# Two of a group's 32 products by C taken off VectorE and GpSimd: TensorE turns the states, ScalarE scales them

## The chip, the cores and the metric

The kernel runs on the 8 cores of one Trainium2 chip. Each core takes two of the 16 batches and all the weights; the cores exchange nothing. A core has TensorE (PE; its weight loads are shown as PEld), VectorE (DVE), ScalarE (ACT), GpSimd (POOL), SyncE (SP, which here only issues DMAs) and 16 DMA engines. The metric is the device time of the slowest core, in microseconds.

## The reference

`x` is (16, 64, 64, 256) float32. Layer 0 normalises by groups of channels, makes three projections to one column, a softmax over a 4096 x 4096 outer product and a sigmoid gate. Layer 1 is a Mamba block on sequences of 64 steps, and it takes most of the time:

```python
xc, z = split(x @ W_in.T)                       # 2 x 512 channels
xc = silu(conv4(xc) + conv_b)
dt_in, Bm, Cm = split(xc @ W_xproj.T)           # 16, 16, 16 columns
dt = softplus(dt_in @ W_dt.T + b_dt)
h_t = exp(dt_t * A) * h_(t-1) + dt_t * xc_t * B_t    # 512 channels x 16 states
y_t = sum over states of h_t * C_t
out = rms_norm((y + xc * D_skip) * silu(z) @ W_out.T) * ln_w
```

The change is in the last product of the recurrence: the states `h` times `C`, where `C` depends on the token and the state's number and not on the channel, and the sum over the 16 states.

## The kernel before, in words

**Tiling.** A batch's 4096 tokens are 8 groups of 512 tokens (8 sequences of 64). Channels lie on partitions: 512 channels are 4 blocks of 128. A group has 16 states x 4 blocks = 64 units of 128 x 512; two units of one state are a **pair**, so a group is 32 pairs, `w` = 0 to 31. Pairs 0 to 15 are the 16 states of blocks 0 and 1, pairs 16 to 31 those of blocks 2 and 3. A core goes through 16 groups. Groups 0 and 7 of a batch differ: in group 0 there is no output of a group before (`prev`, `outp` false), in group 7 no group to prepare (`proj` false). The other 12 are called middle groups here.

**One pair**, through the engines. ScalarE writes the decays exp(dt A) of pair `w` into PSUM (`hbank[w % 2]`, two slots, L1288), one Exp for each half. GpSimd writes `drive[w % 3]` (three slots, L1383). VectorE scans the pair. Where VectorE also multiplies by C, it scans in place in `hbank` and writes the product to `prod[w % 4]`: in halves (L1601, L1608, L1610), or at full width where something else stands between scan and product (L1628, L1636). Where GpSimd multiplies (pairs of `POOL_PAIRS`), VectorE scans from `hbank` into `prod` at full width (L1628), and GpSimd multiplies in place (L1372), after it has written drive `w + 2`. TensorE adds up the products in `ybank`: 8 transposes for each pair (L903), a step later; the pair of GpSimd comes behind the VectorE pair that follows it.

**The order** is written out by hand; each engine has its own in-order program with semaphores. A step is one pair; `v` = 2w and 2w + 1 are its two half steps. Tables such as `OUT_PE`, `Z_ACT` or `SILU_ACT` say in which half step an engine does a piece of the next group's projections or of the last group's output. Of these the text speaks of:

- ScalarE at step `w` waits until `hbank[w % 2]` is free (the product of pair w - 2 where VectorE makes it, else the scan of pair w - 2), makes the two Exp of pair `w`, and then does what the tables give for `v` = 2w, 2w + 1. At `SILU_ACT = 44` (step 22) it loads the Silu table, applies Silu to the next group's `xc` and loads the Exp table again (L1231 to L969).
- An output tile takes 10 matmul and transpose instructions of TensorE (`OUT_PE`, L851 and L855), square, logarithm and root on ScalarE (`OUT_ACT`, L1247, L1252, L1258), and scale and residual on VectorE (`OUT_DVE`, L1542 and L1548). Four tiles a middle group, on VectorE at pairs 5, 10, 15 and 21.
- VectorE gates `ybank` at pair 16 and pair 0 (L1559), which waits for all sums of the half, and makes `u` at pairs 28 and 31 (L1535).

## Time and profile before

| | us |
|---|---|
| median of 3 runs | 2166.68 (2166.66, 2166.68, 2198.56) |
| the profiled execution, its own time | 2188.28 |
| its span on the slowest core (core 7) | 2186.2 |
| its span on core 0 | 2154.7 |

| engine, core 7 | busy us | share |
|---|---|---|
| VectorE | 2024.3 | 93% |
| GpSimd | 1643.4 | 75% |
| TensorE | 1570.7 | 72% |
| ScalarE | 1514.0 | 69% |

The shares are over the whole span, which has two softmax stretches in it in which TensorE and GpSimd idle. In the stretches of the groups VectorE and GpSimd are both busy over 93% of the time. Busy times are read by groups of instructions, and a stretch by the start of one instruction and the start of the next one on the same engine.

### The profile page before, as it was taken

The page shows a single profiled execution, that of the slowest core. Times are in us where ns is not written, and L with a number is a line of the kernel's source. Part 1 is how long each engine was busy: PE and PEld are TensorE (multiplying, and loading weights), DVE is VectorE, ACT ScalarE, POOL GpSimd, SP SyncE. Part 2 cuts the span into 40 slices and gives each one's busy share as a digit, 9 for nine tenths or more (in the row PEclk, how much of TensorE's full clock was granted, in tenths as well). Part 3 has the DMA queues.
Part 4 walks back from the last instruction along what each step waited for, and adds up shares of the span by engine and source line. Part 5 has one row for each costly group of instructions (what it writes and reads, how often), then busy time and mean ns, then how long its engine had stood idle before and what let it go on. Part 6 is the DMA issues. An engine that isn't in the chain of part 4 may idle for free.

```text
span 2186.2 us, 22358 instructions; the slowest of 8 cores (2154.7 to 2186.2 us)
## 1 busy us (share of the span) xinstructions
PE 1570.7 (72%) x7188; PEld 1085.6 (50%) x7188; DVE 2024.3 (93%) x1893; ACT 1514.0 (69%) x2251; POOL 1643.4 (75%) x756
## 2 busy tenths in 40 slices
PE   7201788989898989897680038878788787879755
...
GB/s 137 20 0 0 35 169 157 163 165 158 164 169 161 169 164 157 166 164 182 206 152 10 0 0 117 158 175 160 168 158 178 165 173 164 171 174 159 176 164 95
DMA packets 170878, 296.39 MB, mean 136 GB/s; under 512 B 20216, under 2 KB 38136, under 8 KB 169992
## 3 DMA queue, kind: packets, MB, share of 16 engines
...
## 4 chain that ended last, share of the span: by engine, by line
DVE 37%; issue 20%; PE 18%; ACT 13%; POOL 9%; DMA 2%; SPq 1%; DVEq 0%; POOLq 0%; ACTq 0%
DVE psum L1601 8%; DVE psum L1628 7%; ACT arena L1114 6%; POOL drive L1383 6%; DVE prod L1628 6%; DVE arena L1465 5%; PE psum L903 5%; DVE prod L1610 4%; DVE prod L1636 2%; POOL prod L1372 2%; PE psum L795 2%; ACT psum L1288 2%; PE psum L896 2%; PE psum L629 1%; PE psum L787 1%
## 5 line engine op out<-in xcount | busy, mean ns | idle before, releaser
L1383 POOL TENSOR_TENSOR drive<-arena 128x1024 f32<-128x1024 f32 x512 | 1197.1, 2367 | 36.4 <-DMA arena<-bc_rows 30.7
L1288 ACT ACTIVATE psum<-arena,amat 128x512 f32<-128x512 f32 x1024 | 664.6, 682 | 306.9 <-DVE prod L1610 202.9
L903 PE MATMUL psum<-ident,prod 128*128 128x128 f32 x4096 | 612.4, 310 | 237.0 <-DVE prod L1610 149.8
L903 PEld LDWEIGHTS psum<-ident,prod 128*128 128x128 f32 x4096 | 543.0, 160 | 397.8 <-DVE prod L1610 239.7
L1601 DVE TENSOR_TENSOR_SCAN psum<-psum,drive 128x512 f32<-128x512 f32 x464 | 540.2, 1210 | 9.1 <-POOL drive L1383 6.6
L1372 POOL TENSOR_TENSOR prod<-prod,arena 128x1024 f32<-128x1024 f32 x176 | 414.9, 2357 | 47.5 <-DVE prod L1628 45.7
L1628 DVE TENSOR_TENSOR_SCAN prod<-psum,drive 128x1024 f32<-128x1024 f32 x176 | 401.3, 2280 | 19.3 <-ACT psum L1288 18.5
L1400 POOL TENSOR_TENSOR xT<-xT,arena 128x512 f32<-128x512 f32 x32 | 39.3, 1268 | 374.9 <-DVE arena L1500 374.9
L1465 DVE CUSTOM_DVE_ANT_0 arena<-arena 128x4096 f32<-128x4096 f32 x64 | 280.8, 4422 | 7.9 <-ACT arena L1114 6.4
L1628 DVE TENSOR_TENSOR_SCAN psum<-psum,drive 128x1024 f32<-128x1024 f32 x104 | 237.8, 2287 | 16.1 <-ACT psum L1288 10.9
L1114 ACT ACTIVATE arena<-arena,nm,x1c 128x4096 f32<-128x4096 f32 x64 | 242.7, 3793 | 11.8 <-DVE num L1465 11.7
L655 PE MATMUL psum<-win,ident 128*128 128x256 f32 x64 | 25.7, 571 | 294.6 <-DVE num L1465 276.1
L795 PE MATMUL psum<-raw,cdiag 128*128 128x512 f32 x448 | 234.2, 654 | 0.0
L655 PEld LDWEIGHTS psum<-win,ident 128*128 128x128 f32 x64 | 18.0, 295 | 298.9 <-issue 142.5
L1608 DVE TENSOR_TENSOR prod<-psum,arena 128x512 f32<-128x512 f32 x232 | 155.7, 671 | 2.3 <-DMA arena<-bc_rows 2.3
L1610 DVE TENSOR_TENSOR prod<-psum,arena 128x512 f32<-128x512 f32 x232 | 156.6, 675 | 0.0
L1636 DVE TENSOR_TENSOR prod<-psum,arena 128x1024 f32<-128x1024 f32 x104 | 126.2, 1213 | 0.3
L795 PEld LDWEIGHTS psum<-raw,cdiag 128*128 128x128 f32 x448 | 85.9, 211 | 70.3 <-issue 70.3
L824 PE MATMUL psum<-win,arena 128*128 128x512 f32 x224 | 117.0, 649 | 1.0 <-DVE osb L1548 1.0
L851 PE MATMUL psum<-wout,arena 128*128 128x256 f32 x448 | 117.3, 409 | 0.0
L787 PE MATMUL psum<-arena,win 128*128 128x512 f32 x224 | 116.5, 647 | 0.0
L851 PEld LDWEIGHTS psum<-wout,arena 128*128 128x128 f32 x448 | 91.4, 208 | 31.0 <-issue 17.9
...
## 6 DMA issues: line engine op xcount, KB each, us to landing
arena<-bc_rows SPq DMA_DIRECT2D x1024, 256.0 KB, 3.8
...
```

Source lines behind the costliest of these rows:

```text
L795: mm = nc.tensor.matmul(seq(pbank[:, 0, :]), cdiag[:, i, tap, :], raw[:, i, :, tap:tap + T], start=(tap == 0), stop=(tap == TAPS - 1))
L851: nc.tensor.matmul(bank[:, 0:C], yg[:, yg_slot(q, k), i * P:(i + 1) * P], wout[:, k, :], start=(k == 0), stop=(k == DK - 1))
L903: last = nc.tensor.matmul(ybank[:, kk, m * P:(m + 1) * P], prod[:, w % SLOTS, kk, m * P:(m + 1) * P], ident[:], start=False, stop=(w % NS ...
L1114: nc.scalar.activation(ee[:, i % 2, :], x0b, ACT.Exp, bias=nm[:, 2, i:i + 1], scale=x1c[:, i:i + 1], accum_out=den[:, i:i + 1]).then_inc(s ...
L1288: nc.scalar.activation(hbank[:, w % 2, kk, :], dt_sb[:, q, k, :], ACT.Exp, scale=amat[:, k, s:s + 1]).then_inc(s_da, 1)
L1372: nc.gpsimd.tensor_tensor(pair, pair, c_sb[:, w % 4:w % 4 + 1, :].to_broadcast([P, 2, GT]), ALU.mult).then_inc(s_pp, 1)
L1383: nc.gpsimd.tensor_tensor(drive[:, (n * PAIRS + w) % DRIVES, :, :], u_sb[:, q, 2 * half:2 * half + 2, :], b_sb[:, w % 4:w % 4 + 1, :].to_b ...
L1465: nc.vector.tensor_tensor_reduce(out=ee[:, i % 2, :], in0=ee[:, i % 2, :], in1=x2b, scale=1.0, scalar=0.0, op0=ALU.mult, op1=ALU.add, accu ...
L1601: nc.vector.tensor_tensor_scan(slot[:, kk, :], slot[:, kk, :], drive[:, (n * PAIRS + w) % DRIVES, kk, :], 0.0, ALU.mult, ALU.add).then_inc ...
L1610: nc.vector.tensor_tensor(prod[:, w % SLOTS, 1, :], slot[:, 1, :], c_sb[:, w % 4, :], ALU.mult).then_inc(s_pr, 1)
L1628: nc.vector.tensor_tensor_scan(wide(state), wide(decay), wide(drive[:, (n * PAIRS + w) % DRIVES, :, :]), 0.0, ALU.mult, ALU.add).then_inc( ...
L1636: nc.vector.tensor_tensor(prod[:, w % SLOTS, :, :], decay, c_sb[:, w % 4:w % 4 + 1, :].to_broadcast([P, 2, GT]), ALU.mult).then_inc(s_pr, 1)
```

## The change

Pairs 9 and 23 of each group become **turned pairs**: neither VectorE nor GpSimd multiplies them by C. `POOL_PAIRS` goes from 11 to 10 entries, and VectorE's products from 21 to 20.

| pair | 9 | 10 | 11 | 12 | 17 | 19 | 20 | 21 | 23 | 24 |
|---|---|---|---|---|---|---|---|---|---|---|
| before | V | G | V | G | G | V | G | V | G | V |
| after | T | V | G | V | G | G | V | G | T | V |

(V VectorE, G GpSimd, T turned; all other pairs are as before.) VectorE scans a turned pair into `prod` at full width. TensorE turns the pair, 8 transposes, into the `hbank` slot whose decays the scan has just used; there tokens lie on partitions, so that C is a column with one number for each partition. ScalarE scales it with 4 activations of 128 x 256 back into `prod`, and only then writes the decays of pair `w + 2` into the slot. TensorE adds the result with 2 matmuls of 512 columns in place of 8 transposes. The columns of C come once a group by 4 transposes of 32 columns and one copy of 128 x 64 (`c_columns`). SyncE no longer loads the C row of a turned pair. The fourth output tile moves from pair 21 to pair 24 on VectorE, and the fourth z block earlier.

```diff
-Z_PE = (14, 24, 34, 46)
+Z_PE = (14, 24, 34, 38)
+CT_PE = 54
+CT_ACT = 54
...
-OUT_PE = (8, 18, 28, 38)
+OUT_PE = (8, 18, 28, 44)
...
-RT_ACT = (46, 60)
+RT_ACT = (48, 60)
...
-Z_ACT = (16, 26, 36, 48)
+Z_ACT = (16, 26, 36, 40)
...
-OUT_ACT = (10, 20, 30, 40)
-OUT_DVE = (5, 10, 15, 21)
+OUT_ACT = (10, 20, 30, 46)
+OUT_DVE = (5, 10, 15, 24)
...
-POOL_PAIRS = (1, 4, 7, 10, 12, 14, 17, 20, 23, 26, 29)
+POOL_PAIRS = (1, 4, 7, 11, 14, 17, 19, 21, 26, 29)
+TURNED_PAIRS = (9, 23)
 NP = len(POOL_PAIRS)
-ND = PAIRS - NP
+NTU = len(TURNED_PAIRS)
+ND = PAIRS - NP - NTU
...
+            def turn_states(n, w):
+
+                pe.wait_ge(s_h, n * PAIRS + (w + 1 + H_CREDIT))
+                for m in range(GTILES):
+                    for kk in range(2):
+                        last = nc.tensor.transpose(wide(hbank[:, w % 2, :, :])[:, (2 * m + kk) * P:(2 * m + kk + 1) * P],
+                                                   prod[:, w % SLOTS, kk, m * P:(m + 1) * P], ident[:])
+                last.then_inc(s_tu, 1)
+
+            def add_turned_states(n, w):
+
+                pe.wait_ge(s_ts, GTILES * (n * NTU + turned_pairs(w + 1)))
+                states = wide(prod[:, w % SLOTS, :, :]).rearrange("p (m k e) -> p k m e", m=GTILES, k=2)
+                for kk in range(2):
+                    last = nc.tensor.matmul(ybank[:, kk, :].rearrange("p (m e) -> p m e", m=GTILES), ident[:],
+                                            states[:, kk, :, :], start=False, stop=(w % NS == NS - 1),
+                                            skip_group_check=True)
+                last.then_inc(s_sum, 1)
...
                     for v in (2 * w, 2 * w + 1):
+                        if v % 2 and turned_pair(w - 1):
+                            turn_states(n, w - 1)
                         if proj:
                             project(v, n + 1, 1 - q, outp)
...
+            def turned_times_c(n, q, w):
+
+                act.wait_ge(s_tu, n * NTU + turned_pairs(w + 1))
+                if turned_pairs(w + 1) == 1:
+                    act.wait_ge(s_ct, n + 1)
+                turned = wide(hbank[:, w % 2, :, :])
+                states = wide(prod[:, w % SLOTS, :, :])
+                for m in range(GTILES):
+                    nc.scalar.activation(states[:, m * 2 * P:(m + 1) * 2 * P], turned[:, m * 2 * P:(m + 1) * 2 * P],
+                                         ACT.Copy, scale=c_cols[:, q, m, w % NS:w % NS + 1]).then_inc(s_ts, 1)
...
-                    if by_pool(w - 2):
+                    if turned_pair(w - 2):
+                        turned_times_c(n, q, w - 2)
+                    elif by_pool(w - 2):
                         act.wait_ge(s_h, n * PAIRS + (w - 1 + H_CREDIT))
                     else:
                         act.wait_ge(s_pr, n * ND + (dve_prods(w - 1) + PROD_CREDIT))
```

What the change moves, at the three places of which the prediction speaks. First VectorE in a middle group, pairs 20 to 24. In a row `hbank` is psum and the C row is arena; the scans are the rows that read drive. Before:

```order
L1628 SCALAR_TENSOR_TENSOR prod<-psum,drive 128x1024
L1628 SCALAR_TENSOR_TENSOR psum<-psum,drive 128x1024
L1542 SCALAR_TENSOR_TENSOR osb<-psum,rms,lnw 128x256
L1636 TENSOR_TENSOR prod<-psum,arena 128x1024
L1548 TENSOR_TENSOR osb<-osb,psum 128x256
L1601 SCALAR_TENSOR_TENSOR psum<-psum,drive 128x512 x2
L1608 TENSOR_TENSOR prod<-psum,arena 128x512
L1610 TENSOR_TENSOR prod<-psum,arena 128x512
L1628 SCALAR_TENSOR_TENSOR prod<-psum,drive 128x1024
L1601 SCALAR_TENSOR_TENSOR psum<-psum,drive 128x512 x2
L1608 TENSOR_TENSOR prod<-psum,arena 128x512
L1610 TENSOR_TENSOR prod<-psum,arena 128x512
```

After:

```order
L1717 SCALAR_TENSOR_TENSOR psum<-psum,drive 128x512 x2
L1724 TENSOR_TENSOR prod<-psum,arena 128x512
L1726 TENSOR_TENSOR prod<-psum,arena 128x512
L1744 SCALAR_TENSOR_TENSOR prod<-psum,drive 128x1024
L1717 SCALAR_TENSOR_TENSOR psum<-psum,drive 128x512 x2
L1724 TENSOR_TENSOR prod<-psum,arena 128x512
L1726 TENSOR_TENSOR prod<-psum,arena 128x512
L1744 SCALAR_TENSOR_TENSOR prod<-psum,drive 128x1024
L1744 SCALAR_TENSOR_TENSOR psum<-psum,drive 128x1024
L1658 SCALAR_TENSOR_TENSOR osb<-psum,rms,lnw 128x256
L1752 TENSOR_TENSOR prod<-psum,arena 128x1024
L1664 TENSOR_TENSOR osb<-osb,psum 128x256
```

Before these are pair 20 (a scan only), 21 with an output tile between scan and product, 22 in halves, 23 (a scan only) and 24 in halves. After they are pair 20 in halves, 21 (a scan only), 22 in halves, 23 (a scan only) and 24 with the output tile.

Second ScalarE, the same steps: Exp rows write psum from `amat`. Before, from the Exp of pairs 21 and 22 to those of pair 24:

```order
L1288 ACTIVATE psum<-arena,amat 128x512 x4
L1231 ACT_TABLE_LOAD
L1231 ACTIVATE arena<-arena 128x1536
L1233 ACTIVATE arena<-psum,cb 128x512
L1235 ACTIVATE lnv<-lnv 128x2
L969 ACT_TABLE_LOAD
L1288 ACTIVATE psum<-arena,amat 128x512 x2
L1225 ACTIVATE arena<-xT,gn,rp 128x512
L1288 ACTIVATE psum<-arena,amat 128x512 x2
```

After, from the Exp of pairs 21 and 22 to those of pairs 25 and 26:

```order
L1404 ACTIVATE psum<-arena,amat 128x512 x4
L1341 ACT_TABLE_LOAD
L1341 ACTIVATE arena<-arena 128x1536
L1343 ACTIVATE arena<-psum,cb 128x512
L1345 ACTIVATE lnv<-lnv 128x2
L1056 ACT_TABLE_LOAD
L1404 ACTIVATE psum<-arena,amat 128x512 x2
L1359 ACTIVATE osb,ssq<-psum 128x256
L1364 ACTIVATE lms<-ssq,eps 128x1
L1370 ACTIVATE rms<-lms 128x1
L1404 ACTIVATE psum<-arena,amat 128x512 x2
L1335 ACTIVATE arena<-xT,gn,rp 128x512
L1272 ACTIVATE prod<-psum,c_cols 128x256 x4
L1404 ACTIVATE psum<-arena,amat 128x512 x4
```

The Silu stands between the Exp of pair 22 and those of pair 23 in both. Square, logarithm and root of the last tile now stand between the Exp of pairs 23 and 24, and the 4 scalings of turned pair 23 ahead of the Exp of pair 25.

Third TensorE around turned pair 9 of the same group. Rows of 8 or 16 with `ident,prod` are sums, two for each pair of GpSimd's; `raw,cdiag` are taps of the convolution. Before, from the sums of pairs 8 and 7:

```order
L903 MATMUL psum<-ident,prod 128x128 x16
L795 MATMUL psum<-raw,cdiag 128x512 x2
L903 MATMUL psum<-ident,prod 128x128 x8
L795 MATMUL psum<-raw,cdiag 128x512 x2
L824 MATMUL psum<-win,arena 128x512 x2
```

After:

```order
L955 MATMUL psum<-ident,prod 128x128 x16
L843 MATMUL psum<-raw,cdiag 128x512
L966 MATMUL psum<-ident,prod 128x128 x8
L843 MATMUL psum<-raw,cdiag 128x512 x3
L955 MATMUL psum<-ident,prod 128x128 x8
L975 MATMUL psum<-prod,ident 128x512 x2
```

One tap stands between the sums of pairs 8 and 7 and the 8 transposes that turn pair 9 (line 966); its sum is the 2 matmuls of line 975, behind the sum of pair 10.

## Rows read from the trace of the kernel before

**Rows 1.** Cores of the profiled execution: span, mean granted TensorE clock.

```profile
core 0: 2154.7 us, clock 0.857
...
core 7: 2186.2 us, clock 0.800
```

**Rows 2.** Core 0: stretch; us; busy PE, PEld, DVE, ACT, POOL; PEclk, DMA, GB/s.

```profile
600.00:700.00 100.00, 80.84 (x414) 55.51 (x413) 99.94 (x96) 72.26 (x116) 97.07 (x45) 0.93 0.55 169
```

**Rows 3.** The same view and stretch, core 7.

```profile
600.00:700.00 100.00, 91.04 (x394) 62.17 (x393) 96.83 (x93) 71.64 (x114) 94.73 (x43) 0.78 0.52 163
```

**Rows 4.** Timeline, VectorE, core 0, pairs 5 to 11: start, us, instructions.

```profile
588.26 2.27 DVE L1628 TENSOR_TENSOR_SCAN psum<-psum,drive 128x1024 f32<-128x1024 f32 x1
...
592.27 2.35 DVE L1601 TENSOR_TENSOR_SCAN psum<-psum,drive 128x512 f32<-128x512 f32 x2
...
595.71 2.29 DVE L1628 TENSOR_TENSOR_SCAN prod<-psum,drive 128x1024 f32<-128x1024 f32 x1
...
601.32 2.34 DVE L1601 TENSOR_TENSOR_SCAN psum<-psum,drive 128x512 f32<-128x512 f32 x2
...
604.75 2.29 DVE L1628 TENSOR_TENSOR_SCAN prod<-psum,drive 128x1024 f32<-128x1024 f32 x1
...
607.78 2.34 DVE L1601 TENSOR_TENSOR_SCAN psum<-psum,drive 128x512 f32<-128x512 f32 x2
```

**Rows 5.** The same, pairs 17, 18, 21, 22, 23 and 26.

```profile
627.68 2.28 DVE L1628 TENSOR_TENSOR_SCAN prod<-psum,drive 128x1024 f32<-128x1024 f32 x1
629.88 2.32 DVE L1601 TENSOR_TENSOR_SCAN psum<-psum,drive 128x512 f32<-128x512 f32 x2
...
638.91 2.28 DVE L1628 TENSOR_TENSOR_SCAN psum<-psum,drive 128x1024 f32<-128x1024 f32 x1
...
642.93 2.34 DVE L1601 TENSOR_TENSOR_SCAN psum<-psum,drive 128x512 f32<-128x512 f32 x2
...
646.45 2.29 DVE L1628 TENSOR_TENSOR_SCAN prod<-psum,drive 128x1024 f32<-128x1024 f32 x1
...
655.50 2.28 DVE L1628 TENSOR_TENSOR_SCAN prod<-psum,drive 128x1024 f32<-128x1024 f32 x1
```

**Rows 6.** Timeline, ScalarE, core 0: an output tile, then the Silu of step 22.

```profile
602.68 0.36 ACT L1247 ACTIVATE sqj<-psum 128x256 f32<-128x256 f32 x1
602.95 0.19 ACT L1247 ACTIVATION_READ_ACCUMULATOR sqj<-psum 128x1 f32 x1
...
603.50 0.20 ACT L1258 ACTIVATE rms<-lms 128x1 f32<-128x1 f32 x1
...
640.36 1.28 ACT L1231 ACT_TABLE_LOAD   x1
...
645.12 1.30 ACT L1288 ACTIVATE psum<-arena,amat 128x512 f32<-128x512 f32 x2
```

**Rows 7.** Groups of instructions, core 7: busy us, mean ns | idle before, releasers.

```profile
L1288 ACT ACTIVATE psum<-arena,amat 128x512 f32<-128x512 f32 x1024 | 664.6, 682 | 306.9 <-DVE prod L1610 202.9 <-DVE prod L1636 52.7 <-DVE prod L1628 47.4
...
L1207 ACT ACTIVATE arena<-psum 128x512 f32<-128x512 f32 x64 | 33.8, 583 | 0.0
...
L1247 ACT ACTIVATE sqj<-psum 128x256 f32<-128x256 f32 x64 | 23.9, 373 | 19.8 <-PE psum L855 14.3 <-PE psum L873 5.5
```

**Rows 8.** Timeline, TensorE, core 0: sums of pairs 8 and 7, then the taps.

```profile
601.46 1.96 PE L903 MATMUL psum<-ident,prod 128*128 128x128 f32 x16 [0.85 <-DVE prod L1610]
603.26 1.88 PE L795 MATMUL psum<-raw,cdiag 128*128 128x512 f32 x4
```

**Rows 9.** Timeline, GpSimd, core 0: drives 17 to 19, product of pair 17.

```profile
623.61 7.00 POOL L1383 TENSOR_TENSOR drive<-arena 128x1024 f32<-128x1024 f32 x3
630.55 2.37 POOL L1372 TENSOR_TENSOR prod<-prod,arena 128x1024 f32<-128x1024 f32 x1
```

**Rows 10.** Timeline, VectorE, core 7: end of pair 8's product.

```profile
618.93 0.68 DVE L1610 TENSOR_TENSOR prod<-psum,arena 128x512 f32<-128x512 f32 x1
```

**Rows 11.** Timeline, TensorE, core 7: sums of pairs 8 and 7.

```profile
620.56 2.27 PE L903 MATMUL psum<-ident,prod 128*128 128x128 f32 x16
```

More of the change, by code:

```diff
@@ L108, with turned_pair, by_vector, turned_pairs @@
 SUM_LAG = 1
-POOL_PAIRS = (1, 4, 7, 10, 12, 14, 17, 20, 23, 26, 29)
+POOL_PAIRS = (1, 4, 7, 11, 14, 17, 19, 21, 26, 29)
+TURNED_PAIRS = (9, 23)
 NP = len(POOL_PAIRS)
-ND = PAIRS - NP
+NTU = len(TURNED_PAIRS)
+ND = PAIRS - NP - NTU
 def by_pool(w):
     return w % PAIRS in POOL_PAIRS
+def turned_pair(w):
+    return w % PAIRS in TURNED_PAIRS
+def by_vector(w):
+    return not by_pool(w) and not turned_pair(w)
+def turned_pairs(w):
+    if w < 0:
+        return turned_pairs(w + PAIRS) - NTU
+    return sum(turned_pair(u) for u in range(w))
+def c_rows(w):
+    return sum(not turned_pair(u) for u in range(w % 4, w + 1, 4))
+C_ROWS = tuple(c_rows(PAIRS - 4 + i) for i in range(4))
 def dve_prods(w):
@@ L125, in dve_prods @@
         return dve_prods(w + PAIRS) - ND
-    return sum(not by_pool(u) for u in range(w))
+    return sum(by_vector(u) for u in range(w))
 def pool_prods(w):
@@ L136, in summed_through @@
 def summed_through(w):
-    return w + 1 + by_pool(w)
+    return w + 1 + (not by_vector(w))
 RC = NG // 2
@@ L395, in build @@
         s_pp = sem("pool_prod_ready")
+        s_tu = sem("states_turned")
+        s_ts = sem("turned_states_times_c")
+        s_ctf = sem("c_columns_full")
+        s_ct = sem("c_columns_ready")
         s_sum = sem("sum_done")
@@ L743, in prologue @@
                     mm.then_inc(s_zf, 1)
+                    if i == 1:
+                        pe.wait_ge(s_ct, n + 1)
                     if i == 2:
@@ L769, in second_bank_free @@
                     pe.wait_ge(s_zd, n * DK + (i + 1))
+                elif kind == "ct":
+                    pe.wait_ge(s_ct, n + 1)
                 else:
@@ L907, in add_states, with c_columns @@
                 last.then_inc(s_sum, 1)
+            def turn_states(n, w):
[13 more added lines that the diff above has]
+                last.then_inc(s_sum, 1)
             def sums(n, w):
-                if not by_pool(w):
+                if by_vector(w):
                     pe.wait_ge(s_pr, n * ND + (dve_prods(w + 1) + PROD_CREDIT))
                     add_states(n, w)
-                    if w % NS and by_pool(w - 1):
+                    for u in (w - 2, w - 1):
+                        if w % NS > 1 and by_pool(u) and (u == w - 1 or turned_pair(w - 1)):
+                            pe.wait_ge(s_pp, n * NP + (pool_prods(u + 1) + POOL_CREDIT))
+                            add_states(n, u)
+                    if w % NS == 1 and by_pool(w - 1):
                         pe.wait_ge(s_pp, n * NP + (pool_prods(w) + POOL_CREDIT))
                         add_states(n, w - 1)
+                    if w % NS and turned_pair(w - 1):
+                        add_turned_states(n, w - 1)
+            def c_columns(bank):
+                for m in range(GTILES):
+                    last = nc.tensor.transpose(bank[:, m * 2 * NS:(m + 1) * 2 * NS], xd[0:2 * NS, m * P:(m + 1) * P],
+                                               ident[0:2 * NS, 0:2 * NS])
+                last.then_inc(s_ctf, 1)
             def step(n, q, proj, outp, following):
@@ L1246, in square @@
                 act.wait_ge(s_of, n * GTILES + (i + 1))
-                nc.scalar.activation(sqj[:], bank[:, 0:C], ACT.Square, accum_out=ssq[:, i:i + 1]).then_inc(s_sq, 1)
+                if i == 0:
+                    act.wait_ge(s_st, n * 32 + STORE_CREDIT)
+                nc.scalar.activation(osb[:, i, :], bank[:, 0:C], ACT.Square, accum_out=ssq[:, i:i + 1]).then_inc(s_sq, 1)
             def log_mean(i, n):
@@ L1614, in step @@
                     half, s = divmod(w, NS)
-                    if not by_pool(w) and not something_between(w):
+                    if by_vector(w) and not something_between(w):
                         pair_in_halves(w)
@@ L1623, in step @@
                     dve.wait_ge(s_db, n * PAIRS + (w + 1 + DRIVE_CREDIT))
-                    if by_pool(w):
+                    if not by_vector(w):
                         dve.wait_ge(s_sum, n * PAIRS + (summed_through(w - SLOTS) + SUM_CREDIT))
                     decay = hbank[:, w % 2, :, :]
-                    state = prod[:, w % SLOTS, :, :] if by_pool(w) else decay
+                    state = decay if by_vector(w) else prod[:, w % SLOTS, :, :]
                     nc.vector.tensor_tensor_scan(wide(state), wide(decay), wide(drive[:, (n * PAIRS + w) % DRIVES, :, :]), 0.0,
@@ L1630, in step @@
                     between(w)
-                    if not by_pool(w):
-                        row_there(dve, s_c, n, w)
+                    if by_vector(w):
+                        c_there(dve, n, w)
                         dve.wait_ge(s_sum, n * PAIRS + (summed_through(w - SLOTS) + SUM_CREDIT))
```

40 lines of the change are left out of this document (33 added, 7 removed).

## The prediction

> **What bounds it now.** I read the view of the cores first. The slowest core, 7, has a span 31.5 us longer than core 0, at a lower mean granted clock of TensorE (0.800 against 0.857) [rows 1]. The busy time by stretches tells the two apart: in 100 us of groups core 0 has VectorE busy for 99.94 us, GpSimd for 97.07, TensorE for 80.84 at a granted clock of 0.93 [rows 2]; core 7 has VectorE 96.83, TensorE 91.04 at 0.78 [rows 3]. Both stretches lie between TensorE's two levels, 1.2 and 2.4 GHz. So VectorE is the bound, GpSimd has some 3% of air, and TensorE costs VectorE something only at the lower clock. What VectorE loses or gains in a group is the change in time.
>
> The timeline of VectorE on core 0 gives prices from start to start. A pair in halves: 592.27 to 595.71, 3.44 us. A full pair with an output tile: 588.26 to 592.27, 4.01. A scan with an output tile: 604.75 to 607.78, 3.03 [rows 4]. A scan alone: 627.68 to 629.88, 2.20 [rows 5].
>
> **VectorE's own work.** Only pairs 9 to 15 and 17 to 25 change. Pairs 9 to 15 before: three in halves, 10 a scan with output, 12 and 14 scans, 15 with output: 3 x 3.44 + 3.03 + 2 x 2.20 + 4.01 = 21.76. After: 9, 11, 14 scans, 10 and 15 with output, 12 and 13 in halves: 6.60 + 8.02 + 6.88 = 21.50. Gain 0.26. Pairs 17 to 25 before: 655.50 - 627.68 = 27.82 [rows 5]. After: four scans (17, 19, 21, 23), four in halves, 24 with output: 8.80 + 13.76 + 4.01 = 26.57. Gain 1.25. That is 1.5 us a middle group, if nothing is waited for. GpSimd has one product fewer, 2.33 us a group (7.00 / 3 [rows 9]); it was not the bound, so this counts as nothing by itself.
>
> **The turned pair 9.** Let P be the end of pair 8's product (601.32, when the scan of pair 9 starts [rows 4]). VectorE then has the scan of 9 (2.20) and pair 10 with its output tile (4.01), and wants the decays of pair 11 at P + 6.21. They are now behind this chain. TensorE starts the sums of pairs 8 and 7 at P + 0.14; their 16 transposes take 1.80, one tap two of the four instructions in 1.88 us (some 0.87) [rows 8]: P + 2.81, and pair 9's scan is over by then. 8 transposes at 0.1125 are 0.90, and with 0.15 to drain they are done at P + 3.86; ScalarE starts 0.1 later. The trace has no scaling of 256 columns by a column of scales. Its spacing lies between that of the 256-wide square, which has none (602.68 to 602.95, 0.27 [rows 6]) and that of the Exp, which has one: 1.30 for two less 0.68 for one is 0.62 at 512 wide [rows 6, 7]; less the 0.21 between a 512-wide copy (0.583) and the 256-wide square (0.373) it is 0.41 to 0.42. I take 0.42, since the Exp has the same kind of operand. Four take 1.68, two Exp 1.30: both decays are there at P + 6.94, 0.73 late. By the low end, 0.27, it is 0.13. Nothing can come out below nothing here, since VectorE has no work to pull ahead.
>
> The Trainium skill, "ScalarE: Activation LUTs", "What ACT_TABLE_LOAD costs", puts an activation with immediate operands at 186 ns + 0.833 ns an element, adds about 93 ns for each column operand and lets neighbours overlap by 93. By that the spacing would be 0.40, and pair 11 late by 0.65 in place of 0.73, about 1 us less in the whole sum. No run here has shown this form yet.
>
> **The turned pair 23, and who is late there.** This is where I part from the change. The Silu of step 22 stands between the Exp of pair 22 and those of pair 23. ScalarE may make the Exp of 22 when pair 20 lets go of its slot. Before, that was the end of pair 20's scan, 638.91; the Silu's table load starts at 640.36, the Exp of 23 at 645.12, and pair 23's scan at 646.45: 7.54 us from release to scan [rows 5, 6]. VectorE had pair 21 with output and pair 22 in between, 4.01 + 3.44 = 7.45, so it hid. After, pair 20 is VectorE's: the slot is free at the end of its product, T, and between T and pair 23 stand only the scan of 21 and pair 22: 2.20 + 3.44 = 5.64. Pair 23 is 7.54 - 5.64 = 1.90 late.
>
> GpSimd alone would cost a part of the same wait: from the end E of pair 17's scan it has product 17, drives 20 and 21, product 19 and drive 22, 5 x 2.33 = 11.7, and VectorE wants drive 22 at E + 3.44 + 2.20 + 3.44 + 2.20 = E + 11.3. These 0.4 to 0.5 lie inside the 1.90, since the Exp of 23 counts from T whatever pair 22 did.
>
> Next is pair 24. Behind the Exp of 23 ScalarE now has the last tile's square, logarithm and root (602.68 to 603.70, 1.02 [rows 6]) and then two Exp, 1.30: 2.3 to 2.4 behind them, against 2.20 of scan: 0.2 late. The turning of 23 itself is hidden: TensorE is free 2.7 us behind pair 22's product, turns in 1.05, ScalarE scales by 1.7 and needs 0.65 for the first Exp, together 3.5 behind the scan of 23, against 4.0 to 4.2 of pair 24, and pair 25 in halves needs only the first Exp. It has 0.5 us of cover; where that is gone the price is what exceeds it.
>
> **What else.** The columns of C are 4 transposes of 32 and a copy of 64 columns, in the groups beside a table load and softplus, at nothing; in each batch's first preparation nothing covers them: 0.4 us twice. Their addition costs TensorE two 512-wide products (4 instructions at 0.43, by the spacing of [rows 8]) in place of 0.90, and 0.90 for turning: about 3.5 us a group with both pairs. At a clock of 0.93 its 19 us of air a 100 take that. Two C rows fewer are loaded: nothing. The square's result goes to `osb`, free since the store of the group before: nothing.
>
> **Sum.** Middle groups: 0.73 - 0.26 + 2.10 - 1.25 = +1.32; 12 of them, +15.8. Group 0 (two): pair 10 has no output and covers only 3.44, so 11 is 1.30 late, and the gain there is 0; pairs 17 to 25 gain 1.24 and lose 1.90: +2.0 each, +4. Group 7 (two): no Silu; 1.30 and GpSimd's 0.45 late, 1.2 gained: +0.6 each, +1.2. With the preparation +0.8 it is +22 us on a core with TensorE at 0.93. With the low end for the scalings it is 16 x 0.6 less, +12.
>
> Core 7's first batch, at 0.78, is dearer: TensorE starts the sums of 8 and 7 at 620.56, 1.0 us behind the product's end (619.5) [rows 10, 11], and its steps take 2.1, 1.05 and 1.05. The decays of 11 are there at P + 8.5, 2.3 late in place of 0.73: 1.5 x 8 = 12 more. So a repetition of the profiled execution would take 2188.3 + 34 = 2222. The median of the runs, 2166.68, lies 21.6 below that execution and within 10 us of cores 0 to 3 with their 2 us around the span; for it I take the sum at the full clock: 2166.7 + 22 = **2188 us**, 1% slower, which a measurement of this kernel (some 2%) does not tell from no change.
>
> **Rivals.**
> - *All waits hide* (chance 0.22). ScalarE and TensorE run ahead of what I read, pair 11 is on time and the Silu does not hold pair 23. Then 1.5 x 16 = 24 us are gained: 2143. For it speaks that the last tile sits at pairs 10 and 24, just where cover is needed; against it the 7.54 us, which the trace shows and the edit leaves as they are.
> - *TensorE becomes what VectorE waits for* (0.16), slower by over 2%. Before, four `prod` slots let TensorE lag without cost; now turning stands in its queue behind sums and taps, and pairs 11 and 25 cannot be scanned before it. If the slowest core has one batch of groups at 0.78, as core 7 had, it adds the 31.5 us between cores 7 and 0 [rows 1] and the 12 above: 2188 + 44 = 2232. It decides once the lag at pair 9 exceeds some 1 us on the core that ends last; the 3.5 us more for TensorE a group speak for it, two runs within 0.02 us of each other against it.
> - *Only one of the waits is real* (0.12): the Silu's stays, pair 11's hides, or the other way: 2166.7 + 22 less 16 x 0.73 or less 14 x 2.1, so 2159 to 2176.
>
> My forecast has 0.5. The range from **2143 to 2222** takes it in with the first and third rival and the repetition of the profiled execution, and leaves out most of the second. Faster by over 2% (below 2123): 0.02, as even the full gain is 1.1%. Slower by over 2% (above 2210): 0.17. Within: 0.81.
>
> **What would show it.** Idle of VectorE ahead of the scans released by ScalarE's Exp: at pair 11 some 0.7 us, at pair 23 some 1.9, at pair 24 some 0.2, in each middle group of core 0, where before VectorE was 99.9% busy. VectorE's busy time falls by some 24 us or a little more and the span does not follow. Four scalings spaced by 0.4 us. If pair 23 starts right behind pair 22's product, the Silu step is wrong; if the idle ahead of pair 11 exceeds 1.5 us at a granted clock of 0.93, TensorE's queue was longer than I read; if the last core runs at 0.78 for a batch and VectorE waits over 2 us at pair 11 there, the second rival holds.

## The result and the profile after

The kernel before took 2166.67 us (median of 4 runs of this comparison), the changed one **2188.43 us** (4 runs, 2186.61 to 2213.59). The ratio is **1.0105, with a 95% interval of 1.0084 to 1.0126**: 1% slower. The forecast was 2188. Ratios below are to the kernel before, run in turn with each kernel, and leave out runs that a lowered clock on one die made longer by over some 1%; milder ones stay in, and beside experiments 1 to 8 they lift the times of the kernel before (up to 2190), so that those ratios read up to 0.5% too low and kernels of different sets are compared by the spans of single cores and by their groups.

The cores of the profiled execution of after (span, mean granted TensorE clock), the first and the slowest:

```profile
core 0: 2180.7 us, clock 0.859
core 3: 2184.9 us, clock 0.856
```

All eight lie between 0.854 and 0.861, the level of core 0 in [rows 1], so core 0 can be set beside core 0 of before (2154.7). The window that answers to [rows 2] (busy PE, PEld, DVE, ACT, POOL, then PEclk, DMA share, GB/s):

```profile
600.00:700.00 100.00, 84.48 (x418) 57.47 (x416) 97.83 (x88) 74.01 (x127) 93.96 (x44) 0.95 0.64 160
```

VectorE was busy for 99.94 us of 100 and is now for 97.83; GpSimd falls from 97.07 to 93.96, TensorE rises from 80.84 to 84.48. VectorE still bounds the kernel, but it now waits. The view of waits, VectorE, core 0 (total, times, longest), after:

```profile
DVE prod L1744 <- ACT psum L1404: 31.2, 35, 2.7
DVE arena L1675 <- PE psum L955: 14.1, 13, 2.0
DVE psum L1717 <- POOL drive L1499: 10.3, 16, 2.0
DVE psum L1744 <- POOL drive L1499: 5.4, 2, 4.3
```

The first three rows before:

```profile
DVE prod L1628 <- ACT psum L1288: 3.6, 7, 0.9
DVE arena L1559 <- PE psum L903: 10.5, 10, 2.0
DVE psum L1601 <- POOL drive L1383: 4.6, 4, 1.6
```

The first is the decays of pairs 11 and 23, as forecast. The third is GpSimd's drive of pair 22. The second is the gate at pair 16, where VectorE waits for TensorE's sums, and the forecast had nothing for it.

**Where the time went.** ScalarE's first z-silu of each group is a clean mark. From the first to the seventh are six middle groups; after, core 0:

```profile
281.01 1.92 ACT L1351 ACTIVATE arena<-arena 128x2048 f32<-128x2048 f32 x1
910.41 1.92 ACT L1351 ACTIVATE arena<-arena 128x2048 f32<-128x2048 f32 x1
```

That is 629.4 us; before, the same marks stand at 279.56 and 901.57, 622.0 us. The table has means over cores: for after all eight, for before cores 0 to 3 (in the row between the batches all eight).

| stretch | before | after | more |
|---|---|---|---|
| six middle groups, first batch | 622.1 | 629.8 (629.4 to 630.2) | 7.7 |
| six middle groups, second batch | 622.2 | 629.6 (628.2 to 631.3) | 7.4 |
| next period, twice | 94.1 to 95.0 | 95.0 to 96.4 | 2 x 1.3 |
| between the batches (scatters by some us) | 330.7 | 332.9 | 2 |
| the end | 112.7 to 113.6 | 114.4 to 115.2 | 1.6 |

Together about 21 us, of which 1.26 in each middle group (forecast: 1.32).

**Inside one middle group.** VectorE, core 0, after: pairs 9, 10, 11, then pair 16, whose scan stands ahead of the gate.

```profile
606.05 2.28 DVE L1744 TENSOR_TENSOR_SCAN prod<-psum,drive 128x1024 f32<-128x1024 f32 x1
608.25 2.28 DVE L1744 TENSOR_TENSOR_SCAN psum<-psum,drive 128x1024 f32<-128x1024 f32 x1
612.73 2.29 DVE L1744 TENSOR_TENSOR_SCAN prod<-psum,drive 128x1024 f32<-128x1024 f32 x1 [0.38 <-ACT psum L1404]
627.99 2.29 DVE L1744 TENSOR_TENSOR_SCAN psum<-psum,drive 128x1024 f32<-128x1024 f32 x1
```

The prices hold: 2.20 from scan to scan, 3.43 for halves, 4.01 for a full pair with output. Pair 11 could start at 608.25 + 4.02 = 612.27 and starts at 612.73, 0.46 late (0.38 of it shown as idle). The same span of pairs 9 to 15 was 21.85 us before and is 21.94 here.

TensorE and ScalarE in that place: sums, taps, the turning (line 966); then the four scalings and the Exp of pair 11.

```profile
606.19 1.97 PE L955 MATMUL psum<-ident,prod 128*128 128x128 f32 x16 [0.85 <-DVE prod L1726]
608.86 1.03 PE L966 MATMUL psum<-ident,prod 128*128 128x128 f32 x8
```

```profile
609.93 1.57 ACT L1272 ACTIVATE prod<-psum,c_cols 128x256 f32<-128x256 f32 x4 [1.51 <-PE psum L966]
```

With P = 606.05 the turning starts at P + 2.81, to the hundredth as forecast, and the scalings at P + 3.88 (forecast 3.96). The Exp follows at 611.38, so the four scalings take 1.45, 0.36 apiece.

Pairs 21, 22, 23, 24 of the same group, VectorE:

```profile
643.72 2.28 DVE L1744 TENSOR_TENSOR_SCAN prod<-psum,drive 128x1024 f32<-128x1024 f32 x1
646.66 2.35 DVE L1717 TENSOR_TENSOR_SCAN psum<-psum,drive 128x512 f32<-128x512 f32 x2 [0.66 <-POOL drive L1499]
...
651.26 2.29 DVE L1744 TENSOR_TENSOR_SCAN prod<-psum,drive 128x1024 f32<-128x1024 f32 x1 [1.07 <-ACT psum L1404]
653.61 2.30 DVE L1744 TENSOR_TENSOR_SCAN psum<-psum,drive 128x1024 f32<-128x1024 f32 x1
```

Pair 20's product ends, and its slot is free, at T = 643.72. Pair 23 starts at T + 7.54, again as forecast. In between, pair 22 waited 0.66 for GpSimd, which costs nothing more, since pair 23 counts from T. Pair 24 is 0.15 late, and not by ScalarE, whose two Exp for it start at 652.09 and take 1.28 (done at 653.37, with VectorE free at 653.46). It is GpSimd:

```profile
634.93 2.36 POOL L1488 TENSOR_TENSOR prod<-prod,arena 128x1024 f32<-128x1024 f32 x1 [1.19 <-DVE prod L1744]
637.24 4.68 POOL L1499 TENSOR_TENSOR drive<-arena 128x1024 f32<-128x1024 f32 x2
641.89 2.35 POOL L1488 TENSOR_TENSOR prod<-prod,arena 128x1024 f32<-128x1024 f32 x1
644.20 4.68 POOL L1499 TENSOR_TENSOR drive<-arena 128x1024 f32<-128x1024 f32 x2
648.85 2.35 POOL L1488 TENSOR_TENSOR prod<-prod,arena 128x1024 f32<-128x1024 f32 x1
```

Product 17, drives 20 and 21, product 19, drives 22 and 23, product 21, and then drive 24, which begins at 651.16 and is there at 653.5, just before VectorE takes pair 24 at 653.61. From pair 17 to pair 24 GpSimd has 8 pieces of 2.33, 18.6 us; VectorE alone would need 16.8 from the same point. So GpSimd is 1.8 to 1.9 late at pair 24, **as late as the Silu makes VectorE anyway**. The experiments turn on this.

**The gate.** TensorE ahead of pair 15's sums, after, in two groups; the third row is the same place before:

```profile
627.80 1.97 PE L955 MATMUL psum<-ident,prod 128*128 128x128 f32 x16 [2.81 <-DVE prod L1752]
731.88 3.49 PE L955 MATMUL psum<-ident,prod 128*128 128x128 f32 x16 [2.81 <-DVE prod L1752]
```

```profile
519.75 1.97 PE L903 MATMUL psum<-ident,prod 128*128 128x128 f32 x16 [2.34 <-DVE prod L1636]
```

TensorE idles 2.81 us there, where it idled 2.34, since the sums just ahead are now 8 transposes and not 16. (Experiment 6 has as many slow groups without this longer idle time.) In one group the 16 transposes take 1.97 us, in the next 3.49. The windows of after over these two places, with the granted clock as the third number from the end:

```profile
627.80:629.60 1.80, 1.80 (x16) 1.80 (x17) 1.80 (x2) 1.28 (x2) 1.80 (x2) 1.00 0.48 151
...
731.88:735.20 3.32, 3.32 (x16) 3.32 (x17) 2.48 (x2) 1.28 (x2) 3.32 (x2) 0.52 0.74 155
```

1.00 against 0.52, that is 2.4 against 1.2 GHz. VectorE pays for it a moment later:

```profile
735.47 1.29 DVE L1675 TENSOR_TENSOR arena<-psum,arena 128x512 f32<-128x512 f32 x2 [1.11 <-PE psum L955]
```

### The profile page after: what moved, and what is told of

It reads as the page before. It is cut to its first block, busy times and chain, and to the rows that moved or that the text cites. A ratio compares the mean times of both kernels' runs of the same rounds, so it can differ in the third digit from the quotient of the medians.

```text
span 2184.9 us, 22798 instructions; the slowest of 8 cores (2175.0 to 2184.9 us)
## 1 busy us (share of the span) xinstructions
PE 1534.5 (70%) x7380; PEld 1045.6 (48%) x7380; DVE 2004.0 (92%) x1825; ACT 1562.2 (72%) x2395; POOL 1607.7 (74%) x740
## 4 chain that ended last, share of the span: by engine, by line
DVE 39%; issue 22%; POOL 13%; ACT 13%; PE 10%; DMA 2%; SPq 1%; DVEq 0%; POOLq 0%; ACTq 0%
POOL drive L1499 9%; DVE psum L1744 7%; DVE prod L1744 7%; DVE psum L1717 7%; ACT arena L1201 6%; DVE arena L1581 6%; DVE prod L1726 4%; PE psum L955 4%; POOL prod L1488 3%; DVE prod L1752 3%; ACT psum L1404 2%; PE psum L671 1%; ACT prod L1272 1%; DMA arena<-bc_rows 1%; POOL xT L1516 1%
## 5 line engine op out<-in xcount | busy, mean ns | idle before, releaser
L955 PE MATMUL psum<-ident,prod 128*128 128x128 f32 x3840 | 547.2, 298 | 266.8 <-DVE prod L1726 152.5
L955 PEld LDWEIGHTS psum<-ident,prod 128*128 128x128 f32 x3840 | 476.4, 154 | 421.3 <-DVE prod L1726 238.8
L1717 DVE TENSOR_TENSOR_SCAN psum<-psum,drive 128x512 f32<-128x512 f32 x412 | 479.6, 1209 | 15.3 <-POOL drive L1499 8.3
L1744 DVE TENSOR_TENSOR_SCAN prod<-psum,drive 128x1024 f32<-128x1024 f32 x192 | 437.9, 2280 | 35.4 <-ACT psum L1404 35.4
L1488 POOL TENSOR_TENSOR prod<-prod,arena 128x1024 f32<-128x1024 f32 x160 | 376.9, 2356 | 82.0 <-DVE prod L1744 80.0
L1581 DVE CUSTOM_DVE_ANT_0 arena<-arena 128x4096 f32<-128x4096 f32 x64 | 280.8, 4422 | 12.3 <-ACT arena L1201 10.7
L1744 DVE TENSOR_TENSOR_SCAN psum<-psum,drive 128x1024 f32<-128x1024 f32 x114 | 260.1, 2282 | 11.5 <-POOL drive L1499 6.2
L843 PE MATMUL psum<-raw,cdiag 128*128 128x512 f32 x448 | 212.5, 606 | 0.0
L1724 DVE TENSOR_TENSOR prod<-psum,arena 128x512 f32<-128x512 f32 x206 | 138.4, 672 | 2.3 <-DMA arena<-bc_rows 2.3
L1726 DVE TENSOR_TENSOR prod<-psum,arena 128x512 f32<-128x512 f32 x206 | 139.2, 676 | 0.0
L1752 DVE TENSOR_TENSOR prod<-psum,arena 128x1024 f32<-128x1024 f32 x114 | 138.3, 1214 | 0.4
L876 PE MATMUL psum<-win,arena 128*128 128x512 f32 x224 | 105.3, 592 | 0.0
## 6 DMA issues: line engine op xcount, KB each, us to landing
win<-win_t SPq DMA_DIRECT2D x1, 1024.0 KB, 11.7
```

The lines of the kernel that those rows point to most:

```text
L843: mm = nc.tensor.matmul(seq(pbank[:, 0, :]), cdiag[:, i, tap, :], raw[:, i, :, tap:tap + T], start=(tap == 0), stop=(tap == TAPS - 1))
L955: last = nc.tensor.matmul(ybank[:, kk, m * P:(m + 1) * P], prod[:, w % SLOTS, kk, m * P:(m + 1) * P], ident[:], start=False, stop=(w % NS ...
L1488: nc.gpsimd.tensor_tensor(pair, pair, c_sb[:, w % 4:w % 4 + 1, :].to_broadcast([P, 2, GT]), ALU.mult).then_inc(s_pp, 1)
L1581: nc.vector.tensor_tensor_reduce(out=ee[:, i % 2, :], in0=ee[:, i % 2, :], in1=x2b, scale=1.0, scalar=0.0, op0=ALU.mult, op1=ALU.add, accu ...
L1717: nc.vector.tensor_tensor_scan(slot[:, kk, :], slot[:, kk, :], drive[:, (n * PAIRS + w) % DRIVES, kk, :], 0.0, ALU.mult, ALU.add).then_inc ...
L1726: nc.vector.tensor_tensor(prod[:, w % SLOTS, 1, :], slot[:, 1, :], c_sb[:, w % 4, :], ALU.mult).then_inc(s_pr, 1)
```

## The experiments

**First theory**, the prediction's: pair 23 waits for ScalarE because the Silu of step 22 stands there, and GpSimd hides in it. **The rival**: part of the loss is TensorE at its lower clock at the gate. The first four kernels ran in turn with the kernel before (2176.68, 31 runs).

**1. The Silu taken out.** Both `Silu` of the conv become a copy and an identity, and with them both table loads go; the kernel then leaves out the Silu of `xc`.

```diff
-... xc_sb[:, q, 0:DK - 1, :], ACT.Silu)
+... xc_sb[:, q, 0:DK - 1, :], ACT.Copy)
-... xc_sb[:, q, DK - 1, :], pbank[:, 0, :], ACT.Silu,
+... xc_sb[:, q, DK - 1, :], pbank[:, 0, :], ACT.Identity,
-                exp_ln_table()
```

> The changed kernel, where at step 22 a copy and an identity stand in place of the two Silu of xc, and the two table loads around them are gone (the output is then not the reference's; 14 groups). Theory 1 (the Silu between the Exp of pair 22 and those of pair 23 makes pair 23 late): the wait of 1.07 us at pair 23 and the one of 0.15 at pair 24 go, the wait for GpSimd's drive at pair 22 (0.65) stays and may grow to 0.9: 14 x 1.0 to 1.2 = 14 to 17 us less than the changed kernel, so about 2172. Rival (pair 23 is late because of GpSimd, or of TensorE's queue): within 4 us of the changed kernel.

Measured: 2186.28 us, 1.0048 (1.0017 to 1.0079). The ratio alone would read as a gain on after's 1.0105, but the six middle groups take 629.4 and 630.7 us on core 0, those of after, and the cores' spans agree within 2 us (table below): a clear miss. VectorE, core 0, pairs 23 and 24:

```profile
649.77 2.28 DVE L1743 TENSOR_TENSOR_SCAN prod<-psum,drive 128x1024 f32<-128x1024 f32 x1
653.31 2.30 DVE L1743 TENSOR_TENSOR_SCAN psum<-psum,drive 128x1024 f32<-128x1024 f32 x1 [1.26 <-POOL drive L1498]
```

Pair 23 is scanned at once, as the first theory says, and pair 24 then waits 1.26 us for its drive. Over the whole of core 0 its waits for decays fall from after's 31.2 us to 16.1, and the two rows of waits for drives rise from 10.3 and 5.4 to these:

```profile
DVE psum L1743 <- POOL drive L1498: 16.1, 14, 1.3
DVE psum L1716 <- POOL drive L1498: 12.1, 16, 1.2
```

The wait moved by one pair and the group gained nothing. This is the **third theory**: two limits, equally late, stand behind each other.

**2. The same edit in the kernel before**, the control.

> Control: the same edit in the kernel before. Theory 1: there the Silu is covered by pairs 21 and 22 but for 0.09 us, so at most 14 x 0.1 = 1.4 us less: 2165. Rival (the Silu costs through ScalarE's load, wherever it stands): some 15 us less here too.

Measured: 2171.79, 0.9964 (0.9922 to 1.0007); six middle groups 620.6 and 619.9 on core 0, 1.4 and 2.3 less. The Silu costs the kernel before nearly nothing, as [rows 5, 6] had it; the ratio does not tell it from nothing.

**3. TensorE kept at work ahead of the gate.** The first tap of half step 30 is made three times; the repeats are overwritten.

```diff
+WARM = 2
...
+                    if v == 30:
+                        for _ in range(WARM):
+                            nc.tensor.matmul(seq(pbank[:, 0, :]), cdiag[:, i, tap, :],
+                                             raw[:, i, :, tap:tap + T], start=True, stop=True)
```

> The changed kernel, with the first tap of the convolution at half step 30 done three times (the first two results are overwritten), so that TensorE idles some 1.1 us in place of 2.8 ahead of the sums of pair 15. Theory 2 (the new wait of VectorE's gate at pair 16, about 1.1 us in 10 of 12 middle groups, comes from the lower granted clock after TensorE's longer idle): the waits for TensorE at the gate fall from 14.1 us in all on core 0 to under 6, and the time by 5 to 9 us, to some 2181. Rival (TensorE is late at the gate because it has more work): 1.7 us more work a group leaves the wait as it is or makes it longer, 2188 or more.

Measured: 2177.23, 1.0008 (0.9984 to 1.0032), 11 us less than after's 2188.43 and 9 less than experiment 1. TensorE in the group in which it had been slow, and the granted clock there:

```profile
731.01 1.96 PE L960 MATMUL psum<-ident,prod 128*128 128x128 f32 x16 [1.09 <-DVE prod L1757]
```

```profile
731.01:732.81 1.80, 1.80 (x16) 1.80 (x17) 1.80 (x2) 1.28 (x2) 1.80 (x2) 1.00 0.68 232
```

The idle time is 1.09 and not 2.81, the clock 1.00, and the gate's wait falls:

```profile
DVE arena L1680 <- PE psum L960: 6.6, 4, 2.1
```

from 14.1 in 13. The six middle groups take 623.2 to 625.7 on the cores at the full clock, 4 to 6 less than in after, and the edit touches nothing else. In all 12 middle groups of core 0 the 16 transposes now take 1.96 to 1.97 us.

**4. GpSimd's product of pair 11 moved to pair 12**, so that pair 11 is halves and needs only one Exp at its start.

```diff
-POOL_PAIRS = (1, 4, 7, 11, 14, 17, 19, 21, 26, 29)
+POOL_PAIRS = (1, 4, 7, 12, 14, 17, 19, 21, 26, 29)
```

> The changed kernel, with GpSimd's product at pair 12 in place of pair 11. Pair 11 is then VectorE's, in halves, and needs only the first of its two decays: its wait of 0.38 us should go, 16 x 0.38 = 6 us (pair 11 has no output tile in any group; in the four groups without output at pair 10 more). The sums of pairs 13 and 12 then stand together as 16 transposes, as before the change, so TensorE's idle ahead of pair 15 is 2.3 us again: by theory 2 the gate's waits go back to the 10.5 us in all of before, 3 to 5 us less. Together 2178. If the wait at pair 11 came from TensorE's queue alone and not from the second Exp: 2188 less 4.

Measured: 2177.92, 1.0021 (0.9994 to 1.0049); six middle groups 623.4 and 626.2 on core 0 (up to 626.6 on the others). Pair 11 starts with no wait, and the gate's wait is 10.0 in 10, about what it was before the change. The edit acts on both places, so it does not say how the gain is shared between them.

**Next: each turned pair alone**, and a version that takes both limits away (the kernel before in turn with them: 2177.82, 14 runs).

**5. Pair 9 alone** turned, with GpSimd's pairs (1, 4, 7, 11, 14, 17, 20, 23, 26, 29) and the tables of before.

> Only pair 9 is turned, with GpSimd at 11 and 14; pairs 17 to 31 and the tables of output, z and residual as in the kernel before. VectorE makes 21 products, GpSimd 10. My sum: pairs 9 to 15 gain 0.26 and wait 0.38 to 0.46 at pair 11, and the gate at pair 16 waits 1.1 us in 6 more groups than before, since TensorE idles 2.8 us ahead of pair 15's sums: +8 to +10, so 2175 to 2177. If the gate's waits came from anything in pairs 17 to 31: +2 only.

Measured: 2175.09, 0.9989 (0.9963 to 1.0016); six middle groups 623.7 and 624.8 on core 0 (620.8 to 625.8 on all), about 2 more than before. Pair 11 waits 0.38, the gate 11.7 in 12. Turning pair 9 costs little. The +8 to +10 expected for it did not come in the groups, since the gate waits only 1.2 us more on core 0 than before, though TensorE idles 2.81 us there as in after.

**6. Pair 23 alone** turned, GpSimd's pairs (1, 4, 7, 10, 12, 14, 17, 19, 21, 26, 29).

> Only pair 23 is turned; pairs 9 to 14 are as in the kernel before (GpSimd at 10, 12 and 14), pairs 17 to 31 and all tables as in the changed kernel. VectorE then makes 20 products, GpSimd 11. My sum: the stretch of pairs 17 to 25 costs 0.65 to 0.9 us more than before in each of 14 groups, and the gate at pair 16 waits as in the kernel before: +9 to +12, so 2176 to 2179. Rival (both turned pairs share the loss evenly, by TensorE's and ScalarE's load): half of the 22 us, and then t9 costs the other half.

Measured: 2203.14, 1.0107 (1.0043 to 1.0171); six middle groups 629.5 and 628.8 on core 0, 7 more than before: all the loss that after has in them. So **the late half of the change makes its loss**. It is dearer than the +9 to +12 expected: VectorE's waits for the drive rise to

```profile
DVE psum L1717 <- POOL drive L1499: 14.3, 16, 1.9
```

and the gate waits 14.9 us in 12 places, as in after (14.1 in 13), where the kernel before's 10.5 was expected:

```profile
415.91 3.63 PE L955 MATMUL psum<-ident,prod 128*128 128x128 f32 x16 [2.33 <-DVE prod L1752]
```

The idle time ahead of the 16 transposes is 2.33 us, that of the kernel before, and yet they are slow (2.5 to 3.6 us) in 8 of the 12 middle groups of core 0; in after, with 2.81 us of idle, it is 8 of 12 too, in experiment 5, with the same 2.81, 7, and in the kernel before 4, at 2.6 to 2.7 us. So either half of the change alone makes more groups slow, and the idle time that the early half lengthens is not needed for it; what else decides stays open.

Two cores of this run had a granted clock of 0.834 and 0.840, so the ratio is wider and higher than the groups alone would give.

**7. The same extra taps in the kernel before.**

> The kernel before with the first tap at half step 30 done three times. Theory 2: the gate's waits for TensorE (10.5 us on core 0, of which 2 x 2 us lie in each batch's last group, which has no taps) fall by some 4 us, and the time with them: 2162. If it were load: 2167 or more.

Measured: 2164.09, 0.9945 (0.9924 to 0.9966); gate 10.5 in 10 to 6.9 in 4 on core 0, six middle groups 618.9 to 619.9 on 7 of the 8 cores, some 2.6 less than before (622.3 and 619.9 on core 0). By the spans of cores in the table below the gain is 3.5 to 6.5 us, 0.2 to 0.3%, and not the 0.55% of the ratio. So the gate's slow transposes were in the kernel before too, and the change made more of them.

**8. Both limits taken away** (v2): pair 20's product is GpSimd's again, so that its slot is free at the end of its scan; the GpSimd pairs behind pair 17 lie further apart; the output tiles sit where ScalarE is late.

```diff
-Z_PE = (14, 24, 34, 38)
+Z_PE = (14, 24, 28, 34)
-OUT_PE = (8, 18, 28, 44)
+OUT_PE = (8, 18, 38, 44)
-Z_ACT = (16, 26, 36, 40)
+Z_ACT = (16, 26, 30, 36)
-OUT_ACT = (10, 20, 30, 46)
-OUT_DVE = (5, 10, 15, 24)
+OUT_ACT = (10, 20, 40, 46)
+OUT_DVE = (5, 10, 21, 24)
-POOL_PAIRS = (1, 4, 7, 11, 14, 17, 19, 21, 26, 29)
+POOL_PAIRS = (1, 4, 7, 12, 14, 17, 20, 25, 27, 29)
```

> Same count of products as the changed kernel (20, 10, 2), laid out anew: GpSimd at 1, 4, 7, 12, 14, 17, 20, 25, 27, 29; turned 9 and 23; output tiles at 5, 10, 21 and 24 (z tiles at half steps 14, 24, 28, 34). Pair 20 is a scan only again and pair 21 has an output tile, so 7.45 us stand between ScalarE's release and pair 23 against the 7.54 it needs, and GpSimd has 17 and 20 in place of 17, 19 and 21. Theory 1: no wait over 0.2 us at pairs 11, 22, 23 and 24; of the 23 us of VectorE's work saved at least half show, unless GpSimd is late at pairs 25 to 30, where it now has three products in five pairs (at most 1 us a group): 2145 to 2160. Rival (turning costs by itself, wherever it stands): 2175 or more.

Measured: **2157.37 us, 0.9915 (0.9889 to 0.9941)**, faster than both kernels: by the spans of cores below, 9 to 12 us under the kernel before (some 0.5%). Six middle groups take 615.3 and 614.4 on core 0, 1.1 to 1.3 us a group less than before. VectorE, core 0, pairs 22, 23, 24:

```profile
640.88 2.35 DVE L1717 TENSOR_TENSOR_SCAN psum<-psum,drive 128x512 f32<-128x512 f32 x2
644.40 2.29 DVE L1744 TENSOR_TENSOR_SCAN prod<-psum,drive 128x1024 f32<-128x1024 f32 x1
646.61 2.27 DVE L1744 TENSOR_TENSOR_SCAN psum<-psum,drive 128x1024 f32<-128x1024 f32 x1
```

No wait stands here, though the Silu does: slot 20 is free at 636.87, pair 23 starts 7.53 later, and pair 21 with output and pair 22 fill the time. What is left is the gate: 13.5 us in 10.

**The test of the third theory.** If two equal limits stand behind each other, taking GpSimd's away alone must leave one wait of 1.9 for ScalarE, and then the same edit on the Silu must pay in full (the kernel before in turn with the last three: 2166.22, 18 runs).

**9. Pair 19's product given to VectorE** (v19): `POOL_PAIRS` loses 19, so GpSimd has 2.33 less between pairs 17 and 24, VectorE 1.24 more a group.

> The changed kernel, with pair 19's product by VectorE in place of GpSimd (21, 9 and 2 products). ScalarE's release of the slot for pair 22 is still the end of pair 20's product, so by theory 1 pair 23 is late by the full 7.54 - 5.64 = 1.90 us (now in one piece, since GpSimd is no longer late at pair 22). VectorE has 1.24 us more work a group and loses the same 1.9 to 2.1: 16 x 1.24 = 20 us more than the changed kernel, 2208. If GpSimd had been the only cause of the waits: they go, 2188 + 20 - 28 = 2180.

Measured: 2206.07, 1.0166 (1.0132 to 1.0201). The wait at pair 23 is 1.84 in one piece:

```profile
660.31 2.29 DVE L1744 TENSOR_TENSOR_SCAN prod<-psum,drive 128x1024 f32<-128x1024 f32 x1 [1.84 <-ACT psum L1404]
```

and in all

```profile
DVE prod L1744 <- ACT psum L1404: 48.3, 37, 3.0
```

against 31.2 in after. Core 0 had a granted clock of 0.842 here; on core 2, at 0.856, six middle groups take 637.5 and 635.0, 5 to 8 more than in after, which is VectorE's added work (6 x 1.24 = 7.4). Taking GpSimd's limit away alone gained nothing.

**10. The same without the Silu** (the edit of experiment 1).

> The same, with the Silu of step 22 left out as in after_nosilu (the output is not the reference's). Theory 3 (behind ScalarE's wait stands one of GpSimd, which has three products in the five pairs 17 to 21; each alone makes pairs 22 to 24 late by about 1.9 us, so taking away one gives nothing): with both taken away all waits at pairs 22 to 24 are gone, 14 x 1.9 to 2.1 = 27 to 29 us less than v19, where the same edit gave the changed kernel only some 4. If the Silu's step costs little wherever it stands: within 6 us of v19.

Measured: 2182.55, 1.006 (1.0043 to 1.0078), some 24 us less than v19 (27 to 29 expected); the six middle groups fall from 640.8 to 626.8 and from 641.5 to 627.0 on core 0, and between cores at the full clock (core 2 of v19 at 0.856, core 5 here at 0.860) from 637.5 to 626.8 and from 635.0 to 624.6. In the group of core 0 that was read (560 to 700 us) no wait is left at pairs 22 to 24, and the total falls to

```profile
DVE prod L1743 <- ACT psum L1403: 19.4, 24, 3.0
```

One edit, three kernels, six middle groups of a batch: nothing in after, 1.4 to 2.3 us in the kernel before, 14.0 to 14.5 in v19 on core 0 and 10.4 to 10.7 at the full clock (6 x 1.84 = 11.0). That is the third theory shown. Neither limit costs anything as long as the other stands.

**11. v2 with the extra taps.**

> v2 with the first tap at half step 30 done three times. On core 0 of v2 the gate waits for TensorE 13.5 us in 10 places, 7 of them in middle or first groups with 1.1 to 1.5 us each. Theory 2: those go, TensorE has no idle left ahead of pair 15's sums: 6 to 9 us less than v2's 2157, so 2149 to 2151. Rival (v2's TensorE has no room for 1.7 us more a group): 2157 or more.

Measured: 0.9928 (0.9898 to 0.9959), the runs behind it 2150.42, 2150.78 and 2155.64 (2149 to 2151 expected). The gate's waits fall to 5.8 in 4, six middle groups to 611.2 and 611.9 on core 0, and the window of core 0 has no gap on VectorE:

```profile
600.00:800.00 200.00, 173.97 (x868) 117.90 (x867) 200.00 (x183) 153.49 (x254) 192.51 (x88) 0.95 0.55 165
```

The ratios do not tell it from v2, but they are to different runs of the kernel before; by groups (2.5 to 4 us a batch) and core spans (10 us) it is faster. Whether the extra work pays at a lower granted clock is another matter: in experiment 3, cores at 0.804 to 0.807 took 660.7 to 662.0 us for six middle groups, where the kernel before took 638.6 at 0.800.

**All kernels by single cores.** The median span of those cores whose mean granted clock was at least 0.853, over all runs of each kernel:

| kernel | us | cores |
|---|---|---|
| before, in turn with 1 to 4 / 5 to 8 / 9 to 11 | 2158.1 / 2161.1 / 2157.8 | 187 / 74 / 105 |
| after | 2180.0 | 36 |
| 1, after without the Silu | 2178.5 | 68 |
| 2, before without the Silu | 2155.9 | 57 |
| 3, after with extra taps | 2170.1 | 83 |
| 4, GpSimd at 12 for 11 | 2170.3 | 80 |
| 5, pair 9 alone | 2166.1 | 68 |
| 6, pair 23 alone | 2178.2 | 17 |
| 7, before with extra taps | 2154.6 | 44 |
| 8, v2 | 2148.7 | 32 |
| 9, v19 | 2191.1 | 13 |
| 10, v19 without the Silu | 2168.3 | 27 |
| 11, v2 with extra taps | 2138.4 | 36 |

## Why the prediction came out, and what it missed

The time and its sign stand, by the main mechanism, but not every step.

**Right.** VectorE's prices; the turning at P + 2.81; pair 23 at T + 7.54; VectorE's busy time falling (2024.3 to 2004.0 on the slowest core of each, 20 us where 24 were said) with no gain in the span. A middle group was put at +1.32 and took +1.26; pairs 17 to 25 at +0.85 and took 28.58 against 27.82 us, +0.76.

**The scaling's spacing, mis-sized.** Taken as 0.42, measured 0.36, between the bounds named (0.27 and 0.42). With the scalings begun 0.08 sooner as well, pair 11 was 0.46 late and not 0.73, and pairs 9 to 15 cost 0.09, not 0.47. The Trainium skill, "ScalarE: Activation LUTs", "What ACT_TABLE_LOAD costs", gives 0.40 by its formula; the 0.36 measured is below it too. The same section states about 1.38 us of drain beside 1.283 for each switch of tables. This trace shows the load, starting 0.02 us behind the end of the Exp ahead of it (643.84 + 1.30), and no drain behind it:

```profile
645.16 1.28 ACT L1341 ACT_TABLE_LOAD   x1
646.46 1.48 ACT L1341 ACTIVATE arena<-arena 128x1536 f32<-128x1536 f32 x1
```

The next instruction starts 1.30 after the load's start. By an estimate with the drain that the Trainium skill states, two switches would put 2.8 us more into the chain to pair 23; the rows above and the 7.54 in both kernels show none of it.

**GpSimd's chain, stopped two drives short.** "GpSimd alone would cost a part of the same wait" was worked out to drive 22 (0.4 to 0.5; the trace shows 0.66 of idle at pair 22). Followed on, over drive 23, product 21 and drive 24, it is 1.8 to 1.9 late, the whole of the Silu's wait. The sum was not changed by it, because the two overlap; but the reason given, that the Silu costs 1.9, is only half, and experiment 1 failed on it. Who had acted on it would have moved the Silu and gained nothing. At pair 24 the forecast's 0.2 was met by 0.15, but not by its reason: square, logarithm, root and two Exp took 2.15 (651.22 to 653.37) and hid behind the 2.20 of the scan, and GpSimd's drive 24 was the late one.

**TensorE's idle time, not followed.** "At a clock of 0.93 its 19 us of air a 100 take that" counted busy time. The granted clock fell ahead of the gate in more groups than before (8 of 12 middle groups of core 0 against 4), and the gate's waits rose from 10.5 to 14.1 us on core 0. Pairs 9 to 15 and 17 to 25 explain 0.09 + 0.76 = 0.85 of the 1.26 us a middle group, and the forecast had 1.32 for them alone; most of the other 0.4 is this gate, which the sum had at nothing. The two errors nearly cancel: part of the agreement to the microsecond is luck.

**The rivals.** "All waits hide" fell. "Only one of the waits is real" fell too, though pair 11's is small. "TensorE becomes what VectorE waits for" can be judged by one run only, that of 2213.59: its cores 0 to 3 had granted clocks of 0.805 to 0.812 and took 2201.6 to 2211.8 us, while cores of the kernel before at 0.803 to 0.812 took 2170 to 2188, in the middle 2178. The change costs some 29 us there, against 22 at the full clock: dearer, but not by the 12 us more that the prediction gave core 7's first batch, nor near the rival's 2232. No trace of that run was kept, so VectorE's waits in it are not shown.
